# One destination of each pair per half of the partitions: count matrices by two matmuls of 64 rows and 49 columns

## The diff under test

The two destinations of a pair no longer share a window of 128 edges. The first one's edges lie in the window's first 64 places (from the pair's first edge), the second one's in the last 64 (gathered by a second indirect transfer that ends where the next pair begins; TensorE shifts the first edges by one partition for that). The marks for tile and destination become 49 columns wide, and each pair has two matmuls of 64 rows and 49 columns, into two banks. ScalarE copies each bank of 10 pairs to every second column. Degrees are sums of the marks (on VectorE), and the sums of signs on ScalarE go. There are 4 buffers of marks, not 3. The edges of the five gathered blocks are fetched two blocks earlier, and their count is spread over the steps behind.

```diff
-GPK = 5
+HE = 64
...
-    TG = NST * NB
+    TG = NST * (NB - 2)
...
-        HOT = GPH * (NW + P)
+        HOT = GPH * (NA + P)
...
-                    out=win[:, k, :, :].rearrange("p n two -> p (n two)"), out_offset=None, in_=flat_pairs,
+                    out=win[:, k, 0:HE, :].rearrange("p n two -> p (n two)"), out_offset=None, in_=flat_pairs,
...
+        def pool_ends(q):
+
+            c0, c1 = batches[q]
+            pool.wait_ge(v_last, q + 1)
+            for c in range(c0, c1):
+                k = c - c0
+                pool.indirect_dma_start(
+                    out=win[:, k, HE:P, :].rearrange("p n two -> p (n two)"), out_offset=None, in_=flat_pairs,
+                    in_offset=bass.IndirectOffsetOnAxis(ap=last_i[:, c:c + 1], axis=0)).then_inc(d_end[k], 16)
+
+        def pool_place(q):
...
+            for h in range(2):
+                pool.tensor_scalar(wrk[:, 1, 0:n, HE * h:HE * h + HE], wrk[:, 0, 0:n, HE * h:HE * h + HE], float(h), -1024.0,
+                                   ALU.is_equal, ALU.mult).then_inc(p_place, 1)
...
-            pool.wait_ge(a_gconv, 2)
-            pool.tensor_scalar(gloc[0:W, P * RPG:WE], gloc[0:W, P * RPG:WE], base[0:W, 6:7], None, ALU.max).then_inc(p_gloc, 1)
-            pool.wait_ge(a_gcount, 2)
-            pool.tensor_tensor(gt[0:W, 1:2], gt[0:W, 2:3], gt[0:W, 3:4], ALU.subtract).then_inc(p_tot, 1)
+                elif t == TG + 3:
+                    pool.wait_ge(a_gconv, 1)
+                    pool.tensor_scalar(gloc[0:W, P * RPG:WE], gloc[0:W, P * RPG:WE], base[0:W, 6:7], None,
+                                       ALU.max).then_inc(p_gloc, 1)
+                elif t == TG + NST:
+                    pool.wait_ge(a_gcount, 2)
+                    pool.tensor_tensor(gt[0:W, 1:2], gt[0:W, 2:3], gt[0:W, 3:4], ALU.subtract).then_inc(p_own, 1)
+                    pool.wait_ge(p_own, own.up())
+                    pool.tensor_scalar(gt[0:W, 1:2], gt[0:W, 1:2], 0.5, None, ALU.mult).then_inc(p_tot, 1)
 
...
-            pool.wait_ge(t_cells, banks_block * NB)
+            pool.wait_ge(t_turn, NB)
...
-        def act_degree(q, c):
-            act.wait_ge(v_shift, c + 1)
-            act.wait_ge(p_set, n_set)
-            for i in range(GD + 1):
-                junk_wait()
-                act.activation(junk[:, 0:P], wrk[:, 0, c - batches[q][0], :], ACT.Sign, bias=cut[:, i:i + 1], scale=-1.0,
-                               accum_out=sgn[:, c, i:i + 1]).then_inc(a_degree, 1)
-                junked.append(a_degree)
...
-                        for h in range(banks_of(t)):
-                            n = banks_upto(t) - banks_of(t) + h + 1
-                            act.wait_ge(t_cells, n)
+                        n = step_groups(i)
+                        for h in range(2):
+                            act.wait_ge(t_cells, bank_no(t, h) + 1)
                             if i == 0 and h == 0 and c >= 2:
                                 act.wait_ge(t_agg, c - 1)
                                 act.wait_ge(d_store[c % 2], 16 * (c // 2))
-                            d0 = GD * (GPS * i + GPK * h)
-                            act.copy(blk[c % 2][:, :, d0:d0 + GD * GPK].rearrange("p a (g d) -> p a g d", d=GD),
-                                     bank[(0, 1, 5, 6)[(2 * t + h) % 4]][:, 0:GPK * NW]
-                                     .rearrange("p (g a d) -> p a g d", g=GPK, d=GD)).then_inc(a_cells, 1)
+                            act.copy(blk[c % 2][:, :, GD * GPS * i:GD * (GPS * i + n)]
+                                     .rearrange("p a (g d) -> p a g d", d=GD)[:, :, :, h],
+                                     bank[(0, 1, 5, 6)[bank_no(t, h) % 4]][:, 0:n * NA]
+                                     .rearrange("p (g a) -> p a g", g=n)).then_inc(a_cells, 1)
                     what, q, b = chores.get(t, ("", 0, 0))
                     if what == "sample":
...
+        def dve_ends(q):
+
+            c0, c1 = batches[q]
+            dve.wait_ge(t_ends, q + 1)
+            dve.wait_ge(p_set, n_set)
+            dve.tensor_scalar(last_i[0:P - 1, c0:c1], bank[4][0:P - 1, 2 * P:2 * P + c1 - c0], -float(HE), 0.0,
+                              ALU.add, ALU.max).then_inc(v_last, 1)
...
-        def dve_place(q, own):
+        def dve_place(q):
+
             n = batches[q][1] - batches[q][0]
-            dl, pen = wrk[:, 0, 0:n, :], wrk[:, 1, 0:n, :]
-            dve.wait_ge(v_tile, q + 1)
-            dve.tensor_scalar(pen, dl, GD - 0.5, 1000.0, ALU.is_ge, ALU.mult).then_inc(v_own, 1)
-            dve.wait_ge(v_own, own.up())
-            dve.tensor_tensor(pen, pen, dl, ALU.add).then_inc(v_place, 1)
+            dve.wait_ge(v_shift, batches[q][1])
+            for h in range(2):
+                dve.tensor_scalar(wrk[:, 1, 0:n, HE * h:HE * h + HE], wrk[:, 0, 0:n, HE * h:HE * h + HE], float(h), -1024.0,
+                                  ALU.is_equal, ALU.mult).then_inc(v_place, 1)
 
         def dve_table(q, own):
             n = batches[q][1] - batches[q][0]
             pen, hi = wrk[:, 1, 0:n, :], wrk[:, 2, 0:n, :].bitcast(I32)
             if q > 1:
-                dve.wait_ge(p_place, q - 1)
+                dve.wait_ge(p_place, 2 * (q - 1))
             else:
-                dve.wait_ge(v_place, q + 1)
-            dve.scalar_tensor_tensor(pen, hi, float(GD), pen, ALU.mult, ALU.add).then_inc(v_own, 1)
-            dve.wait_ge(v_own, own.up())
+                dve.wait_ge(v_place, 2 * (q + 1))
+            dve.wait_ge(v_tile, q + 1)
+            c0, c1 = batches[q]
+            dve.tensor_reduce(cntg[:, c0:c1, :], pen.rearrange("p n (d e) -> p n d e", d=GD), AX.X, ALU.add).then_inc(v_own, 1)
+            dve.wait_ge(v_own, own.up())
+            dve.scalar_tensor_tensor(pen, hi, 1024.0, pen, ALU.add, ALU.add).then_inc(v_own, 1)
+            own.up()
             dve.scalar_tensor_tensor(wrk[:, 2, 0:n, :], hi, -128.0, win[:, 0:n, :, 0],
                                      ALU.mult, ALU.add).then_inc(v_table, 1)
 
...
-            dve.tensor_tensor(cn, sgn[:, c0:c1, 1:GD + 1], sgn[:, c0:c1, 0:GD], ALU.subtract).then_inc(v_own, 1)
+            dve.tensor_scalar(cn, cn, -1.0 / 1024.0, None, ALU.mult).then_inc(v_own, 1)
...
-            for v, o, w in ((1, hot_src(h), P), (0, hot_pos(h), NW)):
+                dve.wait_ge(t_cells, 2 * last_step(h - NHOT) + 2)
+            for v, o, w in ((1, hot_src(h), P), (0, hot_pos(h), NA)):
                 place = tab[:, c % NTAB, v, g0:g0 + 2 * q].rearrange("p (q t) -> p q t", t=2)

...
+        def pe_ends(q, tabs):
+
+            c0, c1 = batches[q]
+            pe.wait_ge(v_firsts, q + 1)
+            if tabs:
+                pe.wait_ge(a_tab, tabs)
+            pe.matmul(bank[4][0:P - 1, 2 * P:2 * P + c1 - c0], ident[:, 1:P], firsts[:, c0:c1],
+                      start=True, stop=True).then_inc(t_ends, 1)
...
-            for h in range(n // GPK):
-                b = bank[(0, 1, 5, 6)[(2 * t + h) % 4]]
-                if bank_before(t, h):
-                    pe.wait_ge(a_cells, bank_before(t, h))
-                for g in range(GPK * h, GPK * h + GPK):
-                    o = NW * (g - GPK * h)
-                    ins = pe.matmul(b[:, o:o + NW], bs[:, q0 + g // 2, :, g % 2], ps[:, q0 + g // 2, :, g % 2],
-                                    start=True, stop=True)
-                ins.then_inc(t_cells, 1)
+            banks = [bank[(0, 1, 5, 6)[bank_no(t, h) % 4]] for h in range(2)]
+            if t >= 2:
+                pe.wait_ge(a_cells, bank_no(t, 1) - 3)
+            for g in range(n):
+                for h in range(2):
+                    ins = pe.matmul(banks[h][:, NA * g:NA * g + NA], bs[HE * h:HE * h + HE, q0 + g // 2, :, g % 2],
+                                    ps[HE * h:HE * h + HE, q0 + g // 2, :, g % 2], start=True, stop=True)
+                    if g == n - 1:
+                        ins.then_inc(t_cells, 1)
```

More of the change, by code:

```diff
@@ L23 @@
 GPH = 20
-NHOT = 3
+NHOT = 4
 NBT = 4
@@ L56, in gnn_program @@
     NT = -(-E // P)
-    NW = GD * NA
     FULL = NA - 1
-    assert N % BD == 0 and NW <= P and GPK * NW <= 512 and NT * P <= EP and NB >= NG1 + 4
+    assert N % BD == 0 and GPS * NA <= 512 and NT * P <= EP and NB >= NG1 + 4
     flat_pairs = pairs.rearrange("r c two -> (r c) two")
@@ L75, in gnn_program @@
     for k, c in enumerate(range(*batches[1])):
-        chores[4 + k] = ("shift", 1, c)
-        chores[11 + k] = ("turn", 1, c)
-    chores.update({8: ("tile", 1, 0), 9: ("place", 1, 0), 10: ("table", 1, 0)})
+        chores[5 + k] = ("shift", 1, c)
+        chores[12 + k] = ("turn", 1, c)
+    chores.update({3: ("ends", 1, 0), 9: ("tile", 1, 0), 10: ("place", 1, 0), 11: ("table", 1, 0)})
     for q in range(1, len(batches)):
         t0 = NST * batches[q][0]
-        for k, c in enumerate(range(*batches[q])):
-            chores[t0 + 2 + 2 * k] = ("degree", q, c)
-        chores[t0 + 10] = ("count", q, 0)
+        chores[t0 + 9] = ("count", q, 0)
         if q + 1 < len(batches):
```

(101 more changed lines are left out.)

## The program it belongs to

```python
h = jnp.maximum(_layernorm(x, axis=-1), 0.0)           # x: 6250 x 128
for Wl, bl, Wr in layers:                              # 128 -> 256 -> 256 -> 128
    agg = segment_sum(h[src], dst, N) / jnp.maximum(segment_sum(1, dst, N), 1.0)
    h = agg @ Wl.T + bl + h @ Wr.T
    h = relu(batch_norm(h, gamma, beta))               # not after the last layer
return x + log_softmax(h, axis=-1)
```

## The kernel as it stood

| what | value |
|---|---|
| median of 3 runs | 1574.87 us (1572.04 to 1578.91) |
| profiled execution, and its span | 1578.08 us, 1576.3 us |
| busy of the span: PE, PEld, DVE, ACT, POOL | 1409.1, 1189.3, 637.0, 561.5, 620.3 us |
| 300 to 500 us: PE, PEld, DVE, ACT, POOL | 192.74, 174.28, 185.41, 167.42, 36.55 us |
| the same stretch: granted clock, DMA share | 1.00, 0.47 |
| 30 to 60 us: PE, DVE, ACT | 8.43, 28.29, 20.98 us of 30 |
| 540 to 560 us: PE, DVE, ACT | 13.87, 8.06, 7.47 us of 20 |
| count matmuls (L1102), 300 to 500 us | 865 + 420 |

### Profiler output for the unedited kernel

One profiled execution on the slowest core, in us unless ns is written; L12 is line 12 of the kernel. 1 busy time (PEld: TensorE's weight loads), 2 busy tenths in 40 slices (PEclk: granted clock), 3 DMA queues, 4 the chain that ended last, 5 costly groups with the idle time before them and its releaser, 6 DMA issues. The chain is left out here.

```text
span 1576.3 us, 31306 instructions
## 1 busy us (share of the span) xinstructions
PE 1409.1 (89%) x13462; PEld 1189.3 (75%) x13462; DVE 637.0 (40%) x1002; ACT 561.5 (36%) x1356; POOL 620.3 (39%) x609
## 2 busy tenths in 40 slices
PE   1599999999999989888988988888988898999997
PEld 1488898989898878666766866666766886888886
DVE  6998898989899632000010100001000211212223
ACT  4887888888887564000000000000000330000001
POOL 2232222121311100666666666566662004666640
PEclk9999999999999989998999999999999999999998
DMA  5254444544544417555555556455551368988992
GB/s 158 84 187 173 178 185 178 184 183 179 187 174 169 178 55 276 169 175 181 193 173 177 198 173 207 151 187 178 203 167 47 109 227 277 318 309 295 316 314 82
DMA packets 83475, 297.64 MB, mean 189 GB/s; under 512 B 17280, under 2 KB 52626, under 8 KB 70108
## 3 DMA queue, kind: packets, MB, share of 16 engines
q1 hardware_dynamic: 51900, 225.46, 40.0%
q0 software_dynamic: 25008, 65.24, 13.2%
q10 hardware_dynamic: 6424, 4.88, 1.0%
HBM read 204.30 MB, written 91.22 MB: 187 GB/s over the span
## 5 line engine op out<-in xcount | busy, mean ns | idle before, releaser
L1109 PE MATMUL bank<-ring,parts 128*128 128x250 f16 (+1 forms) x8624 | 1059.6, 274 | 61.1 <-issue 57.4
L1109 PEld LDWEIGHTS bank<-ring,parts 128*128 128x128 f16 (+1 forms) x8624 | 822.6, 99 | 210.2 <-issue 112.2
L501 POOL DMA_INDIRECT hots<-table,src_i x518 | 492.1, 950 | 479.3 <-DMA table<-parts 175.4
L640 ACT CAST ring<-bank 128x490 f16<-128x490 f32 x625 | 322.5, 586 | 81.8 <-PE bank L1102 78.7
L858 DVE TENSOR_TENSOR hots<-iotas,tab 128x2560 f16<-128x2560 f16 (+1 forms) x232 | 277.5, 1247 | 2.5 <-PE bank L1102 1.1
L1643 ACT ACTIVATE Z<-bank,vec 128x250 f32<-128x250 f32 x48 | 19.9, 468 | 435.3 <-PE bank L1127 317.3
L1102 PE MATMUL bank<-hots 128*128 128x98 f16 x2080 | 136.8, 212 | 33.2 <-DVE hots L858 30.7
L1102 PEld LDWEIGHTS bank<-hots 128*128 128x128 f16 x2080 | 120.3, 99 | 47.0 <-DVE hots L858 36.3
L867 DVE SCALAR_TENSOR_TENSOR agm<-bank,bnw,rcb 128x250 f32<-128x250 f32 x40 | 17.2, 474 | 331.6 <-PE bank L1109 233.7
L858 DVE TENSOR_TENSOR parts<-iotas,tab 128x2560 f16<-128x2560 f16 (+1 forms) x118 | 139.5, 1223 | 3.1 <-PE bank L1102 1.7
L462 POOL DMA_INDIRECT rows_i<-in_dst_rows_dram,row_i x25 | 40.5, 1620 | 194.3 <-DVE row_i L736 188.5
(11 more groups left out here) (177 smaller groups left out, 757.4 us busy)
## 6 DMA issues: line engine op xcount, KB each, us to landing
c_blocks<-ring SPq DMA_DIRECT2D x25, 3062.5 KB
ring<-c_blocks SPq DMA_DIRECT2D x39, 1562.5 KB
ring<-c_blocks SPq DMA_DIRECT2D x39, 1500.0 KB
rcb<-rc_row SPq DMA_DIRECT2D x68, 125.0 KB
hots<-table,src_i POOLq DMA_INDIRECT x518
Z<-in_x_dram SPq DMA_DIRECT2D x4, 768.0 KB, 6.8
table<-parts SPq DMA_DIRECT2D x2, 1536.0 KB
table<-parts ACTq DMA_DIRECT2D x2, 1536.0 KB
```

Source lines behind the costliest of these rows:

```text
L501: pool.indirect_dma_start(out=got[layer][:, 5 * (r % NGOT) + i, :], out_offset=None, in_=tables[layer], in_offset=bass.IndirectOffsetOnAxi ...
L640: act.copy(blk[c % 2][:, :, d0:d0 + GD * GPK].rearrange("p a (g d) -> p a g d", d=GD), bank[(0, 1, 5, 6)[(2 * t + h) % 4]][:, 0:GPK * NW] ...
L1109: return pe.matmul(bank[b][:, 0:BD], view[0:r, a, part, m * P:m * P + P], blk[s][0:r, a, :], start=(a, part) == (0, 0), stop=(a, part) == ...
```

## On the chip

Change in run time: +4.5%.

The change made the kernel slower: 1645.53 us (1640.97 to 1649.62) against 1574.32 us, a ratio of 1.045 with a 95% interval of 1.0428 to 1.0473. The profiled execution has a span of 1642.5 us against 1576.3.

A forecast was written before the change was run, and what follows sets the result against it. TensorE was taken to bound the first layer, VectorE just behind. A loss of 1.1 us a block (+25 us over 23 blocks), less about 5 us at the start and 5.57 at the layer's end, gave 1588 us, range 1515 to 1690.

The forecast's parts named there:

- loses the degree sums and gains one copy a block: First layer, ScalarE: its work changes only by these two items, and it does not bound; it was busy 167.42 of 200 us.
- a loss of 1.1 us a block on TensorE: First layer, building blocks: count matmuls go from 6.0 to 7.6 us, less 0.5 of saved waits; +25 us over 23 blocks.
- halving the marks returns almost nothing: First layer, VectorE: 73.8 us of marks become about 37, returning only TensorE's idle time, 0.7 us a block at most.
- the count matmuls: TensorE, each block: 250 instead of 125, half-height ones side by side at 40 ns a pair, so 5 us a block.
- the change of tile: TensorE, each step: going to half-height tiles and back loses about 0.2 us; 13 steps make 2.6 us a block.
- the end of the layer: First layer's end: the earlier group window removes the 5.57 us in which TensorE waited.
- the start: Start of the kernel: the change gives back about 5 us.

## Afterwards

### Why the prediction had the right side and the wrong reason

**The main cause was not in the prediction.** The kernel became slower because ScalarE's copy of the counts from PSUM to the block now puts each bank's counts into every second 2-byte column: 490 elements take 900 ns where they took 582. The prediction forecast 1588 us, 13 us slower; the kernel took 1645.5, 71 us slower. The step that failed is the one that said ScalarE "loses the degree sums and gains one copy a block" and didn't bound. It counts the copies and leaves each at its old price, without a reason. The copy's shape in the profile is indeed the same, 128 x 490 from float32 to float16, but the way it writes is not.

Three runs show the cause. With the copy made to write its ten columns side by side (the contiguous write), and all else of the change kept, it took 585 ns and the kernel 1577.0 us (the block's columns then stand in another order, so this prices the write and is no finished kernel). With the kernel before changed only so that its copy writes every second column, the copy took 888 ns and the kernel 1632.5 us against 1573.8. With the strided write kept and the read of PSUM made contiguous, the copy took 894 ns and the kernel 1647.3 us. The strided write is thus the cause of 68.5 of the 71 us.

**The side was luck.** Slower was forecast from a loss of 1.1 us a block on TensorE that did not come. Without the strided write the kernel is 0.3% from the one before.

**How 0.3 us become 3 us a block.** Copies follow each other at a pitch that grew as well: four in a row span 1.98 us before and 2.99 after, so, with one copy's time taken off, the pitch is (1.98 - 0.58) / 3 = 0.47 us and (2.99 - 0.90) / 3 = 0.70 us. At 26 copies a block that is about 6 us more, and ScalarE's 15.2 us a block (155.16 us over 10.24 blocks with the contiguous write) become 20.3 busy (178.71 over 8.79). It had some 4 us of room under TensorE's 19.7, and that is overrun. The rest, from 20.3 to 22.8 us a block, is not shown by a run of its own. The waits point to the two engines waiting for each other: the four banks hold two steps, so TensorE waits for copies (25.8 and 14.2 us between 90 and 608 us at its two kinds of matmul), and ScalarE runs dry where TensorE stops making counts (18.4 us of its idle time from 300 to 500 us). Waits that have nothing to do with the copy can have a part in it, as TensorE's for VectorE's marks (12.1 us between 90 and 608 us). More banks were not tried.

**Right: halving the marks returns almost nothing.** VectorE's marks fell from 1172 to 672 ns, and with the contiguous write VectorE had 48 of 200 us free where it had 15, yet as many blocks passed as before. TensorE held the pace.

**Off in size: the count matmuls.** The prediction took 40 ns for a pair of half matmuls and 0.2 us a step for the change of tile, 7.6 us a block in place of 6.0. The halves do run side by side: one starts 13 ns behind the other, where 49 columns alone would need about 21 ns (an estimate from the 107 ns of an aggregation matmul of 250 columns). So a pair takes 27 ns, and the change costs the 0.2 us a step that was forecast: 3.4 + 2.6 = 6.0 us, no change. A step of ten pairs and seven aggregations takes 1.23 us before and after. So the forecast loss of 1.1 us a block on TensorE was wrong; with the contiguous write a block took 0.28 us longer, and where these come from was not taken apart. The Trainium skill states both halves of this: "TensorE: Matmul & The Clock Gate", in its part 3 on packing small matmuls, that matmuls on different row groups run concurrently, and "TensorEngine Tiling (Array Packing)", under key properties, that a change of tiling mode drains the engine. The trace fits both, with half matmuls of 49 columns 13 ns apart, and, with the contiguous write, weight loads that idle 0.25 us ahead of each of 244 groups of count matmuls.

**Right: the end of the layer.** The 5.57 us in which TensorE waited for GpSimd are gone; the stretch behind the last block became 6.4 us shorter. A part of the rest is TensorE's clock, which the prediction left out: behind that wait the granted clock was 0.50 (the level of 1.2 GHz, 554.6 to 557.5 us), and from the check of the totals to the end of the layer it took 1.22 us. Without the wait the clock there was 1.00 (the level of 2.4 GHz) and it took 0.73. **Too high: the start**, 5 us forecast; the first block was stored 0.1 us later with the strided write and 1.5 us earlier with the contiguous one.

So without the strided write the whole change comes to almost nothing (1577.0 us against 1573.8): 6 us at the end and 1.5 at the start, against 24 x 0.28 = 6.7 us in the blocks.

### What to carry to other kernels

When a copy keeps its element count but gets another access pattern, its old price doesn't hold: look at the innermost stride of the write before calling an engine free (here it was 2-byte elements; others weren't tried). With the cheap copy ScalarE was busy 155 of 200 us, 135 of them in this copy: that leaves room for a copy a third dearer, not for one that takes half as long again. And relief for the second busiest engine is worth only the idle time of the busiest: here 0.7 us a block at most.

### What the runs showed of the hardware

ScalarE's copy of 490 float32 counts from PSUM into float16 in SBUF took 582 to 585 ns with ten columns side by side and 888 to 900 ns with every second column. From the 245-element copies (452 and 645 ns) the cost of one more element is about (585 - 452) / 245 = 0.54 ns in the first case and (900 - 645) / 245 = 1.04 ns in the second. This is a rough estimate, since those copies also have rows of five and not ten; the pitch of copies in a row, 0.47 and 0.70 us, gives a like difference, 0.23 us over 490 elements or 0.47 ns each. The read side didn't matter: one element every 49 in PSUM and contiguous elements cost the same (900 and 894 ns with the strided write, and 585 ns with the strided read alone).

The Trainium skill's page "SBUF — State Buffer" says, in the note under "Door 1: The DMA port swizzle", that accesses within one 16-byte line run at full bandwidth, so that a stride is free up to 8 elements of bf16. For ScalarE's writes of float16 these runs differ: a stride of two elements, four of which lie in such a line, cost 54% more (900 against 585 ns, in two kernels that differ in the write alone), and the measurement decides. Whether float32 or a stride of four would behave alike was not tried.
